# A Strassen-Winograd stage with its products reordered and its high part multiplied against both halves of z at once

## The chip, the cores and the metric

The kernel runs on one core of one Trainium2 chip. The metric is the device time of one execution in microseconds (us). A profiled execution has, beside its time, a span: from its first to its last recorded instruction. Engine names below: TensorE (PE in the profile, its weight loads PEld), VectorE (DVE), ScalarE (ACT), GpSimd (POOL) and SyncE, whose queue SP (SPq) issues every DMA of this kernel.

## The reference

x is 2048x512 and adj is 2048x2048, both float32. With n(.) the degree normalisation, the reference computes

```
a = (adj + adj.T) * 0.5 + eye           # then rows and columns scaled by deg**-0.5
y = (adj @ n(a)) @ x
out = layernorm(x + y, axis=-1)         # no gain, no bias, eps 1e-5
```

## The kernel before

**The two stages.** The first stage forms z = n(a) @ x in sixteen panels of 128 rows; its matmuls are 128x128 by 128x512. The second forms adj @ z. Here adj is cut into 2x2 quarters and z into 2x2 quarters (upper and lower rows, left and right 256 columns), and the seven products of Strassen's scheme in Winograd's form replace eight. Both stages split each float32 operand in a high and a low part and add three matmuls: high by high, high by low, low by high (`passes`, L567 to L569).

**The second stage.** It runs over eight pairs: pair i holds the row blocks i and i+8 of adj, 128 rows each. The four quarters of a pair arrive transposed as tiles a11, a12, a21, a22 (128x1024 each, from a scratch tensor in DRAM). VectorE makes four sums of them, s1 = a21+a22, s2 = s1-a11, s4 = a12-s2, s3 = a11-a21 (`side_sum`, L1086); s3 is written over a21. For each of the seven products, in the order of the list PRODUCTS, ScalarE copies the high part into one of four ring buffers (`side_high`, L832) and VectorE subtracts it from the tile to leave the low part in place (`side_low`, L1093). TensorE then does 8 chunks of three 128x256 matmuls into one of four PSUM accumulators (`multiply2`), some products going on top of what an accumulator already holds. After each product VectorE adds the accumulator to a quarter of the row blocks of x (`add_product`, L1106). So a product's place in the list is a slot: slot s of pair i is "after product s", counted from 0.

**VectorE's order** is written out by hand at the end of the program: in slot s it adds product s, then at s = 3 turns one more half panel (below), at s = 1 to 4 makes a sum for the next pair, at s = 5 and 6 takes the statistics of a finished row block (L1111, L1116), and makes the low part of the product four further on.

**Normalising.** GpSimd makes the reciprocal deviation (`rstd_of`, L554 to L559), ScalarE subtracts the mean and scales (`normalise`, L837, L840), SP stores. The last pair's rows are normalised by VectorE.

**Turning.** adj's rows have to be transposed for the second stage. VectorE transposes half panels in 32x32 blocks (`turn`, L998), SP loads them before (`load_strips`, L400) and stores them to the scratch after (`keep_turned`, L406). There are 32 such halves; 26 are done in the first stage, and the last six one in each of the pairs 0 to 5, in a single late buffer.

**SP's order** in the second stage is, for each i: load the four tiles of pair i+1 (`load_side`, L416, four DMAs each, order a21, a22, a11, a12, each behind the product that frees its buffer), store the rows of pair i-1, load x for pair i+1, then

```
if LATE + i < 2 * NB:
    keep_turned(LATE + i)            # waits for the turn of pair i
if LATE + i + 1 < 2 * NB:
    load_strips(LATE + i + 1)
```

All of it is one queue in program order, so the loads of pair i+2 stand behind the turn of pair i.

**At the seam** the last panel of z is finished after TensorE's first stage: ScalarE scales it, GpSimd makes three differences (`z_difference`, L518), ScalarE and VectorE split them (L797, L972).

Of the kernel before, what the change touches and what calls it, by code (L numbers as in the profile page):

```python
def build(nc, x, adj, out):
# [44 lines left out]
    PRODUCTS = [("a11", B11), ("s1", T1), ("s2", T2), ("s4", B22), ("s3", T3), ("a12", B21), ("a22", T4)]  # L46
# [12 lines left out]
    with ctx:  # L59
# [48 lines left out]
        turned_late = at("turned_late", [P, CB, 2, P], F32, w_hi_at + SLOT)  # L108
        strips = [at(f"strips{e}", [P, NS, 2, P], F32, early_at + (1 + e) * SLOT) for e in range(2)]
        turned = [at(f"turned{e}", [P, CB, 2, P], F32, early_at + (3, 0)[e] * SLOT) for e in range(2)]  # L110
        zs_at = early_at + 4 * SLOT
        z_top = at("z_top", [P, D], F32, zs_at)[:]
        z_bot = at("z_bot", [P, D], F32, zs_at + D * F)[:]
# [22 lines left out]


# [46 lines left out]
        acc_x = [ps[:, 0, 0:H], ps[:, 1, 0:H]]  # L184
        acc_y, acc_z = ps[:, 2, 0:H], ps[:, 3, 0:H]
# [51 lines left out]
        s_sum = sem("sum_made")  # L237
        s_hi2 = sem("hi2_ready")
# [3 lines left out]
        s_c = sem("product_added")  # L242
        s_stat = sem("stats_made")
# [110 lines left out]
        SUMS = ["s1", "s2", "s4", "s3"]  # L354

        def low_of(j):
            i, (name, _) = j // 7, PRODUCTS[j % 7]
            return side_r[i % 2]["a11_lo" if name == "a11" else name]
# [5 lines left out]
        LAST = 7 * PAIRS  # L364

        @block.sync
        def _(sp):
# [40 lines left out]
            def load_side(i, name):  # L408
                e, (row2, half) = i % 2, (int(name[1]) - 1, int(name[2]) - 1)
                done = {"a11": 1, "a12": 6, "a21": 5, "a22": 7}[name]  # L410
                if i >= 2:
                    sp.wait_ge(s_mm2, 7 * (i - 2) + done)
                    if name in ("a11", "a22"):
                        sp.wait_ge(s_sum, 4 * (i - 2) + 4)
# [62 lines left out]
        def _(pool):  # L477
# [50 lines left out]

            pool.wait_ge(s_cb, main_parts(NB))
# [31 lines left out]
            for q in range(2 * PAIRS):  # L561
                rstd_of(q)

        @block.tensor
        def _(pe):
# [146 lines left out]
            def multiply2(i, s):  # L712
                j, (_, b) = 7 * i + s, PRODUCTS[s]
                acc = (acc_x[i % 2], acc_z, acc_x[i % 2], acc_z, acc_x[i % 2], acc_y, acc_x[i % 2])[s]
                seen = (7 * (i - 1), 7 * (i - 1) + 4, 7 * i + 1, 7 * i + 2, 7 * i + 3, 7 * (i - 1) + 6, 7 * i + 5)[s]
                pe.wait_ge(s_lo2, j + 1)
                if seen > 0:
                    pe.wait_ge(s_c, seen)
                hi, lo = ring[j % RING], low_of(j)
                for c in range(HK):  # L720
                    if i == 0 and c == HK - 1:
                        pe.wait_ge(s_zl, 4 * c + (1 if b == B11 else 2 if b == T1 else 3 if b in (B21, B22) else 4))
                    last = passes(acc, hi[:, KK[c]], lo[:, KK[c]], z_part(c, b, 1, 0)[:, 0], z_part(c, b, 1, 1)[:, 0],
                                  s in (0, 1, 5) and c == 0, c == HK - 1, s in (2, 3, 4, 6))
# [8 lines left out]
        def _(act):  # L733
# [86 lines left out]
            def side_high(j):  # L820
# [7 lines left out]
                if name in SUMS:  # L828
                    act.wait_ge(s_sum, 4 * i + SUMS.index(name) + 1)
                else:  # L830
                    act.wait_ge(s_raw[name][i % 2], 64 * (i // 2 + 1))
                nc.scalar.activation(ring[j % RING], raw_of(j), ACT.Copy).then_inc(s_hi2, 1)  # L832

# [45 lines left out]
            side_high(2)  # L879
# [3 lines left out]
            z_high(HK - 1, B21, 2, blocks(z_bot, 2))  # L883
            side_high(3)
            act.wait_ge(s_zd, 4 * HK)
            z_high(HK - 1, T2, 3, z_part(HK - 1, T2, 3, 1, False))
            for j in range(RING, LAST):
                side_high(j)
                if j % 7 == 3 and j > 7:
                    normalise(2 * (j // 7) - 2)  # L890
                if j % 7 == 4 and j > 7:
                    normalise(2 * (j // 7) - 1)

        @block.vector
        def _(dve):
# [167 lines left out]
            def side_sum(i, n):  # L1063
                f, e, name = side_f[i % 2], i % 2, SUMS[n]
                loaded = 64 * (i // 2 + 1)
                if name == "s1":
                    dve.wait_ge(s_raw["a21"][e], loaded)
                    dve.wait_ge(s_raw["a22"][e], loaded)
                    if i >= 2:
                        dve.wait_ge(s_mm2, 7 * (i - 2) + 2)  # L1070
# [6 lines left out]
                elif name == "s4":  # L1077
# [4 lines left out]
                else:  # L1082
                    a, b, op = f["a11"], f["a21"], ALU.subtract
                if n > 0:
                    dve.wait_ge(s_sum, 4 * i + n)
# [9 lines left out]
            def add_product(i, s):  # L1095
                e, j = i % 2, 7 * i + s
                r, h = ((0, 0), (1, 1), (0, 1), (0, 1), (1, 1), (0, 0), (1, 0))[s]
# [74 lines left out]
```

## Time and profile before

| what | value |
|---|---|
| time, median of 3 runs | 394.67 us (394.19 to 395.78) |
| profiled execution | 395.9 us, span 394.1 us, granted clock 0.999 |
| TensorE busy | 380.3 us, 97% of the span, 2457 matmuls |
| VectorE busy | 311.8 us, 79% |
| ScalarE busy | 170.9 us, 43% |
| GpSimd busy | 120.0 us, 30% |
| DMA | 80.15 MB, 203 GB/s mean |

The profiled execution took 1.2 us more than the median of the runs, and 1.8 us of its time lie outside the span. Busy time of TensorE counts a matmul until its modelled end, and neighbours overlap; what a matmul costs in a row of them is the distance between two starts. The second stage takes from about 222.7 us to the end.

### The profile page before, as it was taken

What the parts mean: (1) busy time and instruction counts of PE and PEld (TensorE: products, weight loads), DVE (VectorE), ACT (ScalarE), POOL (GpSimd) and SP (SyncE); (2) the same over time, 40 slices, a digit from 0 to 9 for tenths busy, and PEclk for the clock granted to TensorE, in tenths of its full rate; (3) what the DMA queues carried; (4) which work ended last, traced back from release to release, by engine and by line L of the source; (5) the groups of instructions that cost most, each with busy time, mean ns of one, the idle gap of its engine ahead of it and who ended that gap; (6) DMA issues with size and microseconds to landing.
All of it is one profiled execution on the core that took longest, in us unless ns stands there. A gap on an engine that the chain in (4) does not pass through costs nothing.

```text
span 394.1 us, 6771 instructions
## 1 busy us (share of the span) xinstructions
PE 380.3 (97%) x2457; PEld 343.5 (87%) x2457; DVE 311.8 (79%) x514; ACT 170.9 (43%) x254; POOL 120.0 (30%) x162
## 2 busy tenths in 40 slices
PE   8989999999999999999999977999999999999994
PEld 7877887888888888888888877999999999999994
DVE  1677888887766779977765789998989999999744
ACT  1655445533344444534342442545363636354520
POOL 1155755632223245524221120404040404040301
PEclk9999999999999999999999999999999999999999
DMA  7999865467364776677777694859595769564001
GB/s 219 343 343 346 229 214 176 142 201 243 111 213 130 248 261 211 222 245 241 258 267 195 176 238 139 232 193 231 188 229 191 212 205 223 191 181 140 28 27 55
DMA packets 69009, 80.15 MB, mean 203 GB/s; under 512 B 6256, under 2 KB 55280, under 8 KB 68976
## 3 DMA queue, kind: packets, MB, share of 16 engines
q1 hardware_dynamic: 68976, 79.72, 67.0%
q8 instruction: 20, 0.33, 0.3%
q14 instruction: 13, 0.11, 0.1%
HBM read 58.72 MB, written 20.97 MB: 202 GB/s over the span
## 4 chain that ended last, share of the span: by engine, by line
PE 73%; DVE 11%; DMA 6%; issue 5%; SPq 3%; ACT 1%; POOL 0%; POOLq 0%; DVEq 0%; ACTq 0%
PE ps L567 21%; PE ps L569 21%; PE ps L568 21%; DMA turned_rows<-turned 5%; PE ps L603 4%; DVE turned L998 3%; PE ps L611 2%; PE ps L573 2%; SPq L400 2%; SPq L416 1%; DVE s L1086 1%; DMA a<-turned_rows 1%; DVE store_lo L968 1%; DVE store_lo L972 1%; PE ps L584 1%
## 5 line engine op out<-in xcount | busy, mean ns | idle before, releaser
L567 PE MATMUL ps<-store_lo,ring 128*128 128x256 f32 x328 | 93.0, 284 | 4.0 <-DVE xy L1106 4.0
L568 PE MATMUL ps<-store_lo,ring 128*128 128x256 f32 x328 | 92.8, 283 | 0.0
L567 PE MATMUL ps<-u_hi,w_hi 128*128 128x512 f32 x176 | 69.6, 396 | 0.0
L569 PE MATMUL ps<-u_hi,store_lo 128*128 128x512 f32 x176 | 68.5, 389 | 0.0
L568 PE MATMUL ps<-u_lo,w_hi 128*128 128x512 f32 x176 | 68.5, 389 | 0.0
L567 PEld LDWEIGHTS ps<-store_lo,ring 128*128 128x128 f32 x328 | 62.9, 192 | 4.6 <-DVE a_r L1093 2.9
L998 DVE STREAM_TRANSPOSE turned<-strips 128x512 f32<-128x512 f32 x52 | 52.3, 1087 | 17.2 <-DMA turned_rows<-turned 16.9
L568 PEld LDWEIGHTS ps<-store_lo,ring 128*128 128x128 f32 x328 | 63.0, 192 | 0.0
L554 POOL TENSOR_SCALAR minus_mean<-mean_var 128x1 f32<-128x1 f32 x14 | 15.5, 1106 | 108.6 <-DVE mean_var L1116 108.6
L832 ACT ACTIVATE ring<-s 128x1024 fp32r<-128x1024 f32 x24 | 25.5, 1061 | 47.3 <-PE ps L569 41.8
L832 ACT ACTIVATE ring<-a 128x1024 fp32r<-128x1024 f32 x32 | 33.6, 1055 | 25.5 <-PE ps L569 20.9
L569 PE MATMUL ps<-store_lo,a_r 128*128 128x256 f32 x152 | 43.0, 283 | 0.0
L569 PE MATMUL ps<-store_lo,s_r 128*128 128x256 f32 x152 | 43.0, 283 | 0.0
L787 ACT ACTIVATE w_hi<-store 128x512 fp32r<-128x512 f32 x40 | 22.2, 620 | 39.1 <-PE ps L569 32.0
L569 PEld LDWEIGHTS ps<-u_hi,store_lo 128*128 128x128 f32 x176 | 33.0, 188 | 7.0
L567 PEld LDWEIGHTS ps<-u_hi,w_hi 128*128 128x128 f32 x176 | 33.1, 188 | 6.5
L568 PEld LDWEIGHTS ps<-u_lo,w_hi 128*128 128x128 f32 x176 | 33.1, 188 | 6.3
L568 PE MATMUL ps<-z_early_r,ring 128*128 128x256 f32 x120 | 34.0, 283 | 0.0
L567 PE MATMUL ps<-z_early_r,ring 128*128 128x256 f32 x120 | 34.0, 283 | 0.0
L1106 DVE TENSOR_TENSOR xy<-ps,xy 128x256 f32<-128x256 f32 x56 | 23.5, 420 | 12.2 <-PE ps L569 12.1
L1093 DVE TENSOR_TENSOR a_r<-a,ring 128x1024 fp32r<-128x1024 f32 x24 | 29.4, 1223 | 4.3 <-ACT ring L832 3.4
L968 DVE TENSOR_TENSOR store_lo<-store,w_hi 128x512 fp32r<-128x512 f32 x31 | 24.9, 850 | 7.1 <-ACT w_hi L787 7.1
(124 smaller groups left out, 825.4 us busy)
## 6 DMA issues: line engine op xcount, KB each, us to landing
a<-turned_rows SPq DMA_DIRECT2D x128, 128.0 KB, 3.2
strips<-adj SPq DMA_DIRECT2D x104, 128.0 KB, 3.0
turned_rows<-turned SPq DMA_DIRECT2D x26, 512.0 KB, 3.6
u_x<-x SPq DMA_DIRECT2D x16, 256.0 KB, 4.4
xy<-x SPq DMA_DIRECT2D x16, 256.0 KB, 2.9
out<-xy SPq DMA_DIRECT2D x16, 256.0 KB, 3.6
lots_s<-adj SPq DMA_DIRECT2D x13, 256.0 KB, 4.4
strips_late<-adj SPq DMA_DIRECT2D x24, 128.0 KB, 3.2
```

What stands on the lines that cost most here:

```text
L400: sp.dma_start(strips_of(h)[S * s:S * s + S].rearrange("p u g c -> p u (g c)"), a_strips[m, e, s]).then_inc(s_strip[e], 16)
L554: nc.gpsimd.tensor_scalar(minus_mean[:, j:j + 1], mean_var[:, j, 0:1], -1.0, None, ALU.mult).then_inc(s_mean, 1)
L567: nc.tensor.matmul(out_, hi, mov_hi, start=first, stop=False, skip_group_check=onto)
L568: nc.tensor.matmul(out_, hi, mov_lo, start=False, stop=False, skip_group_check=onto)
L569: return nc.tensor.matmul(out_, lo, mov_hi, start=False, stop=last, skip_group_check=onto)
L603: last = nc.tensor.transpose(tp[bank_of(k, i)][:, b - b0], src[:, 0], ident[:])
L787: nc.scalar.activation(hi_of(n)[:, CB * c:CB * c + CB], store[:, CB * c:CB * c + CB, REST[n] - 1], ACT.Copy).then_inc(s_hi, 1)
L832: nc.scalar.activation(ring[j % RING], raw_of(j), ACT.Copy).then_inc(s_hi2, 1)
L968: nc.vector.tensor_tensor(store_lo[:, tiles, REST[n] - 1], store[:, tiles, REST[n] - 1], hi_of(n)[:, tiles], ALU.subtract).then_inc(s_lo, 1)
L998: nc.vector.transpose(turned_of(h)[:, :, g].rearrange("p t (q u) -> p u t q", u=NS), strips_of(h)[:, :, g].rearrange("p u (t b) -> p u t b ...
L1093: nc.vector.tensor_tensor(low_of(j), raw_of(j), ring[j % RING], ALU.subtract).then_inc(s_lo2, 1)
L1106: nc.vector.tensor_tensor(y, acc, y, ALU.add).then_inc(s_c, 1)
```

## The change

PRODUCTS is reordered: the raw tile a12 comes second and s1 fourth, s4 sixth. The late turn goes from slot 3 to slot 5 ("behind the sixth"). A chunk's high-by-high and high-by-low matmuls, which share their weights, become one 128x512 matmul against the high and the low half of z side by side (`z_both`); its right half, the cross part, is accumulated in the other 256 columns of the PSUM bank. ScalarE copies that cross half out (`keep_cross`) and GpSimd adds it to x (`add_cross`). The very last product keeps the three 256-column matmuls. The sum s3 goes from VectorE to GpSimd (`third_sum`). ScalarE normalises two slots later, and statistics move by one slot or stay. The loads of a12 wait for product 2 instead of 6, those of a22 no longer for the sums. The core of it:

```diff
-    PRODUCTS = [("a11", B11), ("s1", T1), ("s2", T2), ("s4", B22), ("s3", T3), ("a12", B21), ("a22", T4)]
+    PRODUCTS = [("a11", B11), ("a12", B21), ("s2", T2), ("s1", T1), ("s3", T3), ("s4", B22), ("a22", T4)]
...
-        acc_x = [ps[:, 0, 0:H], ps[:, 1, 0:H]]
-        acc_y, acc_z = ps[:, 2, 0:H], ps[:, 3, 0:H]
+        acc_x = [ps[:, 0], ps[:, 1]]
+        acc_y, acc_z = ps[:, 2], ps[:, 3]
...
+            def third_sum(i):
+                f = side_f[i % 2]
+                pool.wait_ge(s_sum, 3 * i + 2)
+                nc.gpsimd.tensor_tensor(f["s3"], f["a11"], f["a21"], ALU.subtract).then_inc(s_s3, 1)
...
             for n in range(len(REST)):
                 c, top, bottom = parts_after(n)
+                if n == len(REST) - 1:
+                    third_sum(0)
...
+            def add_cross(i, s):
+                e, j = i % 2, 7 * i + s
+                r, h = PLACES[s]
+                kept = LAST - 3 if j == LAST - 1 else j
+                pool.wait_ge(s_cp, kept + 1)
+                pool.wait_ge(s_c, kept + 1)
+                pool.wait_ge(s_x2[e], 32 * (i // 2 + 1))
+                y = xy[e][:, r, h * H:h * H + H]
+                nc.gpsimd.tensor_tensor(y, cross[:, kept % 4], y, ALU.add).then_inc(s_cx, 1)
...
+            for i in range(PAIRS):
+                add_cross(i, 0)
+                if i > 0:
+                    rstd_of(2 * i - 1)
+                for s in range(1, 3):
+                    add_cross(i, s)
+                if i + 1 < PAIRS:
+                    third_sum(i + 1)
+                for s in (3, 4, 5, 6) if i < PAIRS - 1 else (3, 4, 6, 5):
+                    add_cross(i, s)
+                rstd_of(2 * i)
...
+                acc = (acc_x[i % 2], acc_y, acc_x[i % 2], acc_z, acc_x[i % 2], acc_z, acc_x[i % 2])[s]
+                seen = (7 * (i - 1), 7 * (i - 1) + 2, 7 * i + 1, 7 * (i - 1) + 6, 7 * i + 3, 7 * i + 4, 7 * i + 5)[s]
                 pe.wait_ge(s_lo2, j + 1)
                 if seen > 0:
                     pe.wait_ge(s_c, seen)
+                    pe.wait_ge(s_cp, seen)
...
+                    if c > 0:
+                        nc.tensor.matmul(acc[:, 0:H], lo[:, KK[c]], z_part(c, b, 1, 0)[:, 0], start=False, stop=False,
+                                         skip_group_check=True)
+                    last = nc.tensor.matmul(acc, hi[:, KK[c]], z_both(c, b), start=not onto and c == 0,
+                                            stop=c == HK - 1, skip_group_check=onto)
...
+            def keep_cross(i, s):
+                j = 7 * i + s
+                if j >= 4:
+                    act.wait_ge(s_cx, j - 3)
...
+                act.wait_ge(s_c, j + 1)
+                acc = (acc_x[i % 2], acc_y, acc_x[i % 2], acc_z, acc_x[i % 2], acc_z, acc_x[i % 2])[s]
+                nc.scalar.activation(cross[:, j % 4], acc[:, H:D], ACT.Copy).then_inc(s_cp, 1)
...
             for j in range(RING, LAST):
                 side_high(j)
-                if j % 7 == 3 and j > 7:
+                if j > RING:
+                    keep_cross((j - RING) // 7, (j - RING) % 7)
+                if j % 7 == 5 and j > 7:
                     normalise(2 * (j // 7) - 2)
-                if j % 7 == 4 and j > 7:
+                if j % 7 == 6 and j > 7:
                     normalise(2 * (j // 7) - 1)
...
-                before = {3: 3, 4: 2, 5: 1}.get(s)
+                before = {1: 1, 4: 4, 5: 3}.get(s)
                 if before:
-                    dve.wait_ge(s_c, 7 * i + before)
+                    dve.wait_ge(s_cx, 7 * i + before)
...
             for i in range(PAIRS):
                 for s in range(7):
                     if 7 * i + s >= 2:
                         add_product(i, s)
-                    if s == 3 and turns:
+                    if s == 5 and turns:
+                        if i == 0:
+                            dve.wait_ge(s_mm2, 2)
                         turn_some(1)
-                    if 1 <= s <= 4 and i + 1 < PAIRS:
+                    if 1 <= s <= 3 and i + 1 < PAIRS:
                         side_sum(i + 1, s - 1)
...
+                    side_low(7 * i + s + RING)
+                    if i == PAIRS - 1 and s >= 5:
                         statistics(2 * i + s - 5)
-                    side_low(7 * i + s + RING)
+                    elif i < PAIRS - 1 and s == 6:
+                        statistics(2 * i)
+                    if i > 0 and s == 0:
+                        statistics(2 * i - 1)
```

## Rows read from the trace of the kernel before

**Rows 1.** Busy time by stretch: start:end, length, then engines, clock, DMA share, GB/s.
```profile
222.70:244.70 22.00, 17.96 (x147) 17.44 (x146) 20.82 (x23) 10.28 (x11) 3.72 (x3) 1.00 0.67 174
244.70:388.70 144.00, 144.00 (x1200) 143.81 (x1199) 125.68 (x165) 67.02 (x74) 33.05 (x43) 1.00 0.60 172
```
**Rows 2.** VectorE's waits, 244 to 388 us: total, times, longest.
```profile
DVE xy L1106 <- PE ps L569: 12.1, 20, 2.5
```
**Rows 3.** Timeline of TensorE, second stage: start, length, engine, line, operation.
```profile
300.11 0.28 PE L568 MATMUL ps<-store_lo,ring 128*128 128x256 f32 x1
300.23 0.28 PE L569 MATMUL ps<-store_lo,a_r 128*128 128x256 f32 x1
```
**Rows 4.** Timeline of TensorE, first stage, matmuls of 512 columns.
```profile
180.19 0.39 PE L569 MATMUL ps<-u_hi,store_lo 128*128 128x512 f32 x1
180.41 0.39 PE L567 MATMUL ps<-u_hi,w_hi 128*128 128x512 f32 x1
```
**Rows 5.** Timeline of VectorE, from one sum s4 to the next.
```profile
281.64 1.21 DVE L1086 TENSOR_TENSOR s<-a,s 128x1024 f32<-128x1024 f32 x1
...
284.24 1.20 DVE L1086 TENSOR_TENSOR a<-a,a 128x1024 f32<-128x1024 f32 x1
285.36 1.20 DVE L1093 TENSOR_TENSOR s_r<-s,ring 128x1024 fp32r<-128x1024 f32 x1
286.49 0.41 DVE L1106 TENSOR_TENSOR xy<-ps,xy 128x256 f32<-128x256 f32 x1
286.93 0.69 DVE L1111 BATCH_NORM_STATS2 stats<-xy 128x6 f32<-128x512 f32 x1
...
287.86 1.19 DVE L1093 TENSOR_TENSOR s_r<-s,ring 128x1024 fp32r<-128x1024 f32 x1
...
294.05 1.22 DVE L1086 TENSOR_TENSOR s<-a,a 128x1024 f32<-128x1024 f32 x1
...
299.88 2.08 DVE L998 STREAM_TRANSPOSE turned_late<-strips_late 128x512 f32<-128x512 f32 x2
301.80 1.21 DVE L1086 TENSOR_TENSOR s<-a,s 128x1024 f32<-128x1024 f32 x1
```
**Rows 6.** Timeline of SP's queue behind the turn of 299.88.
```profile
301.99 0.33 SPq L406 DMA_DIRECT2D turned_rows<-turned_late  x1
...
304.99 0.59 SPq L416 DMA_DIRECT2D a<-turned_rows  x1
```
**Rows 7.** Timeline of SP's queue, sixteen loads of tiles issued without a wait.
```profile
225.31 8.06 SPq L416 DMA_DIRECT2D a<-turned_rows  x16
```
**Rows 8.** DMAs of the scratch tensor, from issue to landing.
```profile
DMA to landing us min/median/max: 2.5/3.3/5.0
```
**Rows 9.** Timeline of VectorE: three subtractions and a transpose while GpSimd makes differences.
```profile
160.62 3.30 DVE L968 TENSOR_TENSOR store_lo<-store,w_hi 128x512 fp32r<-128x512 f32 x3
163.84 1.10 DVE L998 STREAM_TRANSPOSE turned<-strips 128x512 f32<-128x512 f32 x1
```
**Rows 10.** Timeline of GpSimd: one difference beside those, one alone.
```profile
163.45 1.07 POOL L518 TENSOR_TENSOR store<-z_bot,store 128x256 f32<-128x256 f32 x1
...
205.50 0.74 POOL L518 TENSOR_TENSOR store<-z_bot,store 128x256 f32<-128x256 f32 x1
```
**Rows 11.** Groups by line and form: busy us, mean ns of one, idle before.
```profile
L968 DVE TENSOR_TENSOR store_lo<-store,w_next 128x512 fp32r<-128x512 f32 x3 | 1.9, 684 | 0.0
L489 POOL TENSOR_TENSOR col_acc<-col_acc,store 128x1024 f32<-128x1024 f32 x1 | 2.4, 2385 | 2.6 <-DVE u_lo L959 2.6
L797 ACT ACTIVATE store_lo<-store 128x256 fp32r<-128x256 f32 x8 | 3.4, 419 | 2.3 <-POOL store L518 2.3
L745 ACT ACTIVATE store<-ps 128x384 f32<-128x384 f32 x10 | 4.8, 485 | 2.7 <-PE ps L611 2.7
```
**Rows 12.** Timeline of VectorE, the first sum for the second pair.
```profile
234.54 1.22 DVE L1086 TENSOR_TENSOR s<-a,a 128x1024 f32<-128x1024 f32 x1
```
**Rows 13.** Timeline of VectorE, the last add of a product.
```profile
388.75 0.42 DVE L1106 TENSOR_TENSOR xy<-ps,xy 128x256 f32<-128x256 f32 x1
```

More of the change, by code:

```diff
@@ L112, in build @@
         z_top = at("z_top", [P, D], F32, zs_at)[:]
+        cross = at("cross", [P, 4, H], F32, zs_at)
         z_bot = at("z_bot", [P, D], F32, zs_at + D * F)[:]
@@ L135, in z_part, with z_both @@
             return of.rearrange("p (n h a) c -> p n h a c", n=n, h=2)[:, :, h]
+        def z_both(c, b):
+            if c < ON_FLY and b in (B11, B21, B22):
+                return z_early_r[:, Z_PLACE[c], (B11, B21, B22).index(b)]
+            if c < ON_FLY:
+                p, q = REST[c], b - T1
+            elif b in (T2, T3, T4):
+                p, q = KK[c] + HK, b - T2
+            else:
+                p, q = KK[c], (B11, T1, B21, B22).index(b)
+            return store_lo[:, CB * q:CB * q + CB, p - 1]
         def slot_pair(name, where):
@@ L409, in load_side @@
                 e, (row2, half) = i % 2, (int(name[1]) - 1, int(name[2]) - 1)
-                done = {"a11": 1, "a12": 6, "a21": 5, "a22": 7}[name]
+                done = {"a11": 1, "a12": 2, "a21": 5, "a22": 7}[name]
                 if i >= 2:
                     sp.wait_ge(s_mm2, 7 * (i - 2) + done)
-                    if name in ("a11", "a22"):
-                        sp.wait_ge(s_sum, 4 * (i - 2) + 4)
+                    if name == "a11":
+                        sp.wait_ge(s_s3, i - 1)
                 for t in range(CB):
@@ L559, in rstd_of @@
                 nc.gpsimd.tensor_tensor(rstd[:, j:j + 1], var_eps[:, j:j + 1], mhalf[:], ALU.pow).then_inc(s_rstd, 1)
-            for q in range(2 * PAIRS):
-                rstd_of(q)
+            def add_cross(i, s):
[18 more added lines that the diff above has]
+                rstd_of(2 * i)
+            rstd_of(2 * PAIRS - 1)
         @block.tensor
@@ L722, in multiply2 @@
                         pe.wait_ge(s_zl, 4 * c + (1 if b == B11 else 2 if b == T1 else 3 if b in (B21, B22) else 4))
-                    last = passes(acc, hi[:, KK[c]], lo[:, KK[c]], z_part(c, b, 1, 0)[:, 0], z_part(c, b, 1, 1)[:, 0],
-                                  s in (0, 1, 5) and c == 0, c == HK - 1, s in (2, 3, 4, 6))
+                    if j == LAST - 1:
+                        last = passes(acc[:, 0:H], hi[:, KK[c]], lo[:, KK[c]], z_part(c, b, 1, 0)[:, 0],
+                                      z_part(c, b, 1, 1)[:, 0], False, c == HK - 1, True)
+                        continue
+                    if c > 0:
[3 more added lines that the diff above has]
+                                            stop=c == HK - 1, skip_group_check=onto)
+                    if c == 0:
+                        nc.tensor.matmul(acc[:, 0:H], lo[:, KK[c]], z_part(c, b, 1, 0)[:, 0], start=False, stop=False,
+                                         skip_group_check=True)
                 last.then_inc(s_mm2, 1)
@@ L828, in side_high @@
                 if name in SUMS:
-                    act.wait_ge(s_sum, 4 * i + SUMS.index(name) + 1)
+                    act.wait_ge(s_sum, 3 * i + SUMS.index(name) + 1)
+                elif name == "s3":
+                    act.wait_ge(s_s3, i + 1)
                 else:
@@ L1076, in side_sum @@
                     a, b, op = f["s1"], f["a11"], ALU.subtract
-                elif name == "s4":
+                else:
                     dve.wait_ge(s_raw["a12"][e], loaded)
@@ L1081, in side_sum @@
                     a, b, op = f["a12"], f["s2"], ALU.subtract
-                else:
-                    a, b, op = f["a11"], f["a21"], ALU.subtract
                 if n > 0:
-                    dve.wait_ge(s_sum, 4 * i + n)
+                    dve.wait_ge(s_sum, 3 * i + n)
                 nc.vector.tensor_tensor(f[name], a, b, op).then_inc(s_sum, 1)
@@ L1110, in statistics @@
                 dve.wait_ge(s_c, 7 * i + (6 if r == 0 else 7))
+                dve.wait_ge(s_cx, 7 * i + (7 if r == 1 or i == PAIRS - 1 else 6))
                 nc.vector.bn_stats(stats[:, r], xy[i % 2][:, r]).then_inc(s_stat, 1)
```

43 lines of the change are left out of this document (29 added, 14 removed).

## The prediction

> **What bounds the kernel now.** I read the busy times by stretch first, then the waits, then the timelines of the engines over one pair, SP's queue last. In the second stage, past its first 22 us, TensorE is busy for all of 144.00 us at granted clock 1.00, while VectorE is busy 125.68 of 144 [rows 1] and has idled 12.1 us for TensorE [rows 2]. So the stage is paced by the starts of matmuls. One of 256 columns follows the last after 0.12 us [rows 3], so a product of 24 is 2.88 us and a pair of seven 20.16 us, which is also the distance from one sum s4 to the next [rows 5]. VectorE is the near second. From start to start a subtraction or sum of 1024 elements takes 1.13 us (284.24, 285.36, 286.49), an add 0.44 ahead of statistics and 0.34 else, taken as 0.37, a statistics pair 0.93 (286.93 to 287.86), a turn 1.92 (299.88 to 301.80) [rows 5]. A pair has 11 sums and low parts, 7 adds, 2 statistics and a turn: 12.43 + 2.59 + 1.86 + 1.92 = 18.8 us, which leaves 1.4 us of slack.
>
> **TensorE's gain.** Matmuls of 512 columns follow each other after 0.22 to 0.23 us [rows 4]. With 0.1200 for 256 columns and 0.2267 for 512 (three starts apart: 0.68 us in the same timeline) a chunk goes from 0.360 to 0.347 us. 55 products of 8 chunks save 440 times 13.3 ns = 5.9 us. A product becomes 2.773 us, a pair 19.41 us. All of it counts only while TensorE sets the pace.
>
> **The late turn in SP's queue.** The turn's two transposes take 2.08 us [rows 5]; SP's store of it goes out 2.11 us after the turn began (299.88 to 301.99), then four strip loads, and the first load of a21 5.11 us after the turn's start [rows 6]. Sixteen tile loads without a wait take 8.06 us, 0.504 each [rows 7]; a22 is the second name, so its last load starts 7 x 0.504 = 3.53 later, at 8.64, and lands after another 3.3 (2.5 to 5.0) [rows 8]. So s1, which needs a22, can start about 12.0 us after the turn did (11.2 to 13.7). Before, the turn started at 279.72 (299.88 less a period) and s1 at 294.05 [rows 5], 14.3 later: covered. After, the turn stands in slot 5 and s1 still in slot 1 of the next pair, three products on: 3 x 2.773 = 8.3 us. The loads' own waits don't matter any more, as SP comes to them later than the products that free the buffers. So VectorE, which works in order, stands 3.7 us at s1 in each of the pairs 1 to 6. Behind s1 are queued the adds, which TensorE's next products on the same accumulators wait for, one product later; that is less cover than the 3.7 us.
>
> **VectorE's cycle.** From s1 to the next turn it does three sums, four low parts and four adds: 7 x 1.13 + 4 x 0.37 = 9.4 us. TensorE's path between them is as long: s1, a low part, add 2 and its copy (about 3.1), products 4 and 5 (5.55), the add. With 12.0 us from turn to s1 the cycle is 21.4 us, over the 20.16 of before, with nothing else counted. The five other instructions between turn and s1 (low parts, adds, statistics: some 6.3 us behind 2.08) fit in the 12.0.
>
> **GpSimd's new work.** s3 leaves VectorE (1.13 us less a pair) and comes to GpSimd, with seven adds of 256 elements. Does that cost VectorE? Three subtractions of 512 elements, each 684 ns alone [rows 11], so 1.9 us in a row, took 3.30 beside GpSimd's differences of 256 [rows 9]: 1.4 us for two whole collisions and a part of a third, about 0.5 each. GpSimd's op took 1.07 instead of 0.74 [rows 10]. So each stands while the other runs. The transpose behind them kept its 1.10 us beside the next difference (163.84 and 163.45 [rows 9, 10]); adds from PSUM and statistics, which like it read one operand of SBUF, are taken as free too. Placing them: the copy of the cross half is 0.42 to 0.49 us by ScalarE's nearest rows, of 256 and of 384 elements [rows 11], hidden, as ScalarE is busy 67.02 of 144 us [rows 1]. Copy 2 is ready during s2, so GpSimd's add goes in between s2 and the low part behind it, 0.5 us lost. Add 3's falls between s4 and its low part, 0.5 us. Adds 0, 1, 4, 5 and 6 fall beside PSUM adds, statistics, turns or the wait for a22: nothing. s3 on GpSimd takes 2.39 us (the 1024-element add [rows 11]) and comes right after cross add 2, in front of s4: about 2.15 us of holding (2.39 less the 0.24 by which 0.74 exceeds the 0.5 lost), of which add 3 covers 0.35: 1.8 us lost. Sum 2.8 us a pair; bounds 0 and 7 x 0.5 + 2.4 = 5.9. I take 2.8, since the order of the two queues is known here. The cycle becomes 12.0 + 9.4 + 2.8 = 24.2 us.
>
> No row has a 1024-element op of GpSimd meeting a VectorE op with two SBUF inputs. The Trainium skill, "SBUF — State Buffer", Who interferes with whom, says that such an instruction of VectorE and a GpSimd instruction that reads SBUF exclude each other for the whole instruction. By it s3 costs nearly its full 2.4 us where VectorE has such work queued; were the port merely shared, half would go and the cycle be near 23. The 0.5 us of the 256-element ops is nearer to the first.
>
> **The seam.** `third_sum(0)` stands in GpSimd's queue ahead of the last three differences of z, and VectorE's low parts meet it: some 2.15 us. One sum less gives 1.13 back, one collision takes 0.5. The first s1 for the second pair moves from 234.54 [rows 12] to about 236.1 (234.5 to 237).
>
> **The end.** In the last pair the statistics at slot 5 wait for copy and cross add of product 5 (0.42 + 0.74 + about 0.2), and the last add stands behind them, until then just in time: 1.35 us more. The last add was at 388.75 [rows 13], 5.35 before the span's end.
>
> **The sum.** First s1 236.1; turn 12.2 later, 248.3; five cycles of 24.2, 369.3; last s1 12.0 later, 381.3. From there product 6 of pair 6 can start when add 4 and its copy are done: 6 x 1.13 + 3 x 0.37 + 2.8 + 0.5 = 11.2, at 392.5; with it 395.3. The last pair has no sums and no turn, so TensorE paces it: 6 x 2.773 + 2.88 = 19.5, to 414.8. End 5.35 + 1.35 + 0.05: span 421.6. The profiled execution before had 1.8 us outside its span: 423.4, and was 1.2 over the median: 422.2, so 422.
>
> **Rivals.** (1) GpSimd's work costs VectorE little; the turn's chain alone decides. For it: at each collision something without two SBUF inputs may stand beside it. Against: the 3.30 us. Without any loss: s1 at 235.6, turn at 245.0, five cycles of 21.4, 352.0, s1 364.0, TensorE then 3.1 + 3 x 2.773 to 375.4, last pair 394.9, end 401.7; as above 402.3. In between lies any partial loss.
> (2) Faster: SP's chain is shorter than counted and s1 finds a22 there, while VectorE, at 17.7 us a pair after losing one sum, has 1.7 us for collisions. Then 395.9 - 5.9 + 1.35 - 1.2 = 390.2. It decides from the point where a22 lands within 8.3 us of the turn's start. Against it: the store and four strip loads alone put the first load at 5.11, and the fastest landing still gives 11.2.
> (3) In between, 393 to 397: turn and s1 closer to 10 us and few collisions, a cycle of 10 + 9.4 + 0.7 = 20.1, that of before, and the end's 1.35: about 396.
> (4) TensorE, idle two times some 2.3 us a pair, falls to the lower of its two clock levels (1.2 of 2.4 GHz); then products of over 5 us set the pace and the time goes far over 432. Against: in the first 22 us of the stage it was busy 17.96 of 22.00 at granted clock 1.00 [rows 1], the same 80% as here.
>
> **How the numbers follow.** Forecast (415 to 432) 0.58; rival 1 and partial collisions (402 to 415) 0.27; faster 0.05; in between 0.03; over 432, by rival 4 or by landings of 5.0 us (six times 1.7 = 10 us more) 0.07. Range 402 to 432. What a measurement can't tell from no change is 0.5%. Faster 0.05, same 0.03, slower 0.92.
>
> **What would show it.** Right: VectorE's sum s1 waits 3 to 4 us for the DMA of a tile in six pairs; turns stand 23 to 26 us apart; TensorE has two gaps of about 2 us a pair, ended by ScalarE's copies; a low part and s4 of up to 3 us beside GpSimd's s3; matmul starts at 0.12 and 0.227 us. Wrong: no wait of VectorE for the tiles, or TensorE without gaps.

## The result and the profile after

The changed kernel takes 427.6 us (median of 4 runs, 426.97 to 428.54) beside 394.45 us for the kernel before on the same chip (4 runs, 394.19 to 395.78). The ratio is 1.0835 [1.0802, 1.0868]. Forecast were 422 us, range 402 to 432. The profiled execution took 426.97 us, its span 425.1; clock 0.978.

TensorE's busy share falls from 97% to 91% of the span, though its busy time rises by 7.2 us: there are stretches at a lower clock, in which matmuls last longer. The other 23.8 of the 31 us that the span has grown by are gaps. The PEclk row is new in its eights: before, the second stage ran at 1.00 throughout [rows 1].

```profile
PE 387.5 (91%) x2017; PEld 325.2 (76%) x2017; DVE 325.3 (77%) x506; ACT 188.3 (44%) x309; POOL 195.4 (46%) x226
...
PEclk9999999999999999999999898999898999989999
```

By stretch (start:end, length; then TensorE, its weight loads, VectorE, ScalarE, GpSimd, granted clock, DMA share, GB/s), the second stage of after answers to [rows 1]. TensorE, there busy for all of 144.00 us, is now idle for 21.6 of 168.70. The two short stretches are 3.4 us each, ahead of and behind 266.30.

```profile
249.90:418.60 168.70, 147.06 (x792) 124.48 (x790) 132.87 (x155) 82.59 (x123) 95.65 (x98) 0.96 0.55 150
262.90:266.30 3.40, 2.87 (x9) 2.52 (x10) 3.40 (x4) 2.92 (x5) 2.94 (x2) 0.52 0.52 168
266.30:269.70 3.40, 3.40 (x21) 3.01 (x20) 3.40 (x2) 1.19 (x2) 3.25 (x2) 0.98 0.41 154
```

What the engines wait for from 222 to 426 us (total, times, longest) has turned round against [rows 2]: there VectorE stood for TensorE, here it stands for the tiles that SP loads behind the turn, and TensorE stands for ScalarE's copies.

```profile
DVE s L1163 <- DMA a<-turned_rows: 16.6, 7, 4.1
PE ps L779 <- ACT cross L906: 26.1, 16, 2.9
```

VectorE's timeline over one cycle (start, length, engine, line, operation; in brackets idle time before and what ended it) stands beside [rows 5]. From turn to turn it is 24.86 us; in the kernel before, a pair was 20.16.

```profile
272.35 2.03 DVE L1077 STREAM_TRANSPOSE turned_late<-strips_late 128x512 f32<-128x512 f32 x2
...
284.96 1.23 DVE L1163 TENSOR_TENSOR s<-a,a 128x1024 f32<-128x1024 f32 x1 [3.60 <-DMA a<-turned_rows]
286.10 1.22 DVE L1170 TENSOR_TENSOR s_r<-s,ring 128x1024 fp32r<-128x1024 f32 x1
...
287.57 1.22 DVE L1163 TENSOR_TENSOR s<-s,a 128x1024 f32<-128x1024 f32 x1
288.70 1.77 DVE L1170 TENSOR_TENSOR a_r<-a,ring 128x1024 fp32r<-128x1024 f32 x1
290.39 0.41 DVE L1185 TENSOR_TENSOR xy<-ps,xy 128x256 f32<-128x256 f32 x1
290.73 3.08 DVE L1163 TENSOR_TENSOR s<-a,s 128x1024 f32<-128x1024 f32 x1
293.73 1.75 DVE L1170 TENSOR_TENSOR a_lo_r<-a,ring 128x1024 fp32r<-128x1024 f32 x1
...
297.21 2.04 DVE L1077 STREAM_TRANSPOSE turned_late<-strips_late 128x512 f32<-128x512 f32 x2
```

GpSimd's timeline beside it shows what each long instruction met: cross add 2 beside the low part of 288.70, s3 beside s4, cross add 3 beside the low part of 293.73.

```profile
288.21 1.18 POOL L596 TENSOR_TENSOR xy<-cross,xy 128x256 f32<-128x256 f32 x1 [5.35 <-ACT cross L906]
289.34 3.38 POOL L552 TENSOR_TENSOR a<-a,a 128x1024 f32<-128x1024 f32 x1
292.69 1.72 POOL L596 TENSOR_TENSOR xy<-cross,xy 128x256 f32<-128x256 f32 x1
```

Sum s4, issued at 290.73, ended at 293.81, which is 1.09 us after s3 ended (289.34 + 3.38 = 292.72). An undisturbed sum takes 1.22, so VectorE did next to none of s4 while s3 ran. That agrees with the Trainium skill, "SBUF — State Buffer", Who interferes with whom, that the two exclude each other for a whole instruction.

SP's queue behind the turn of 272.35 is the sequence of [rows 6, 7]: store, four strip loads, sixteen tile loads. The last line is the DMAs of the scratch tensor, from issue to landing, as in [rows 8].

```profile
274.41 0.33 SPq L426 DMA_DIRECT2D turned_rows<-turned_late  x1
274.78 2.60 SPq L420 DMA_DIRECT2D strips_late<-adj  x4
277.42 7.72 SPq L436 DMA_DIRECT2D a<-turned_rows  x16
```
```profile
DMA to landing us min/median/max: 2.5/3.6/6.0
```

TensorE's timeline shows a stretch at half clock up to 266.35: what follows a 256 column matmul starts 0.21 us later, what follows one of 512 columns 0.43. Then comes the undisturbed spacing of 0.12 and 0.23. A product that had waited for a copy stands below them.

```profile
264.21 0.42 PE L777 MATMUL ps<-store_lo,a_r 128*128 128x256 f32 x1
264.42 0.63 PE L779 MATMUL ps<-store_lo,ring 128*128 128x512 f32 x1
264.85 0.41 PE L777 MATMUL ps<-store_lo,a_r 128*128 128x256 f32 x1
...
266.97 0.28 PE L777 MATMUL ps<-store_lo,a_r 128*128 128x256 f32 x1
267.09 0.39 PE L779 MATMUL ps<-store_lo,ring 128*128 128x512 f32 x1
267.32 0.28 PE L777 MATMUL ps<-store_lo,a_r 128*128 128x256 f32 x1
...
288.28 0.47 PE L779 MATMUL ps<-store_lo,ring 128*128 128x512 f32 x1 [2.45 <-ACT cross L906]
```

At the end (VectorE's timeline), the statistics wait for GpSimd's add of product 5 and the last add comes 1.37 us after the last matmul's end (418.4 us); in [rows 13] it stands without a wait.

```profile
417.45 0.69 DVE L1191 BATCH_NORM_STATS2 stats<-xy 128x6 f32<-128x512 f32 x1 [1.40 <-POOL xy L596]
...
419.77 0.42 DVE L1185 TENSOR_TENSOR xy<-ps,xy 128x256 f32<-128x256 f32 x1
```

### The profile page after: what moved, and what is told of

Its sections match the earlier page's. It is cut to its first block, busy times and chain, and to the rows that moved or that the text cites. A ratio compares the mean times of both kernels' runs of the same rounds, so it can differ in the third digit from the quotient of the medians.

```text
span 425.1 us, 6123 instructions
## 1 busy us (share of the span) xinstructions
PE 387.5 (91%) x2017; PEld 325.2 (76%) x2017; DVE 325.3 (77%) x506; ACT 188.3 (44%) x309; POOL 195.4 (46%) x226
## 4 chain that ended last, share of the span: by engine, by line
PE 61%; DVE 15%; issue 11%; DMA 6%; SPq 5%; ACT 1%; POOL 1%; POOLq 0%; DVEq 0%; ACTq 0%
PE ps L614 13%; PE ps L616 13%; PE ps L615 13%; PE ps L779 8%; DMA a<-turned_rows 6%; DVE s L1163 6%; SPq L436 4%; PE ps L777 3%; PE ps L650 3%; DVE xy L1185 2%; PE ps L658 2%; PE ps L620 2%; DVE a_lo_r L1170 2%; SPq L420 1%; DVE a_r L1170 1%
## 5 line engine op out<-in xcount | busy, mean ns | idle before, releaser
L779 PE MATMUL ps<-store_lo,ring 128*128 128x512 f32 x320 | 121.5, 418 | 25.3 <-ACT cross L906 25.3
L596 POOL TENSOR_TENSOR xy<-cross,xy 128x256 f32<-128x256 f32 x56 | 61.8, 1104 | 77.3 <-ACT cross L906 77.3
L779 PEld LDWEIGHTS ps<-store_lo,ring 128*128 128x128 f32 x320 | 62.5, 199 | 42.5 <-DVE s_r L1170 15.9
L906 ACT ACTIVATE cross<-ps 128x256 f32<-128x256 f32 x55 | 20.9, 379 | 59.0 <-DVE xy L1185 57.0
L779 PE MATMUL ps<-z_early_r,ring 128*128 128x512 f32 x120 | 44.7, 400 | 1.2 <-ACT cross L906 0.7
L893 ACT ACTIVATE ring<-a 128x1024 fp32r<-128x1024 f32 x32 | 33.7, 1054 | 19.7 <-PE ps L779 12.6
L777 PE MATMUL ps<-store_lo,a_r 128*128 128x256 f32 x126 | 38.4, 305 | 0.0
L777 PE MATMUL ps<-store_lo,s_r 128*128 128x256 f32 x136 | 38.0, 279 | 0.0
L1170 DVE TENSOR_TENSOR s_r<-s,ring 128x1024 fp32r<-128x1024 f32 x24 | 29.9, 1245 | 2.7 <-ACT ring L893 2.7
L509 POOL TENSOR_TENSOR col_acc<-col_acc,store 128x128 f32<-128x128 f32 (+8 forms) x19 | 20.5, 1077 | 23.3 <-DVE u_lo L1038 17.9
L552 POOL TENSOR_TENSOR a<-a,a 128x1024 f32<-128x1024 f32 x8 | 26.1, 3256 | 8.6 <-DVE s L1163 8.6
```

The lines of the kernel that those rows point to most:

```text
L552: nc.gpsimd.tensor_tensor(f["s3"], f["a11"], f["a21"], ALU.subtract).then_inc(s_s3, 1)
L596: nc.gpsimd.tensor_tensor(y, cross[:, kept % 4], y, ALU.add).then_inc(s_cx, 1)
L777: nc.tensor.matmul(acc[:, 0:H], lo[:, KK[c]], z_part(c, b, 1, 0)[:, 0], start=False, stop=False, skip_group_check=True)
L779: last = nc.tensor.matmul(acc, hi[:, KK[c]], z_both(c, b), start=not onto and c == 0, stop=c == HK - 1, skip_group_check=onto)
L1170: nc.vector.tensor_tensor(low_of(j), raw_of(j), ring[j % RING], ALU.subtract).then_inc(s_lo2, 1)
```

## The experiments

The theory was the prediction's: the turn three products ahead of s1 makes the chain store, strips, tiles the path (12 us), and GpSimd's new work adds 2.8 us to the rest of VectorE's cycle. The rivals were that one of the two alone does it, or that the new matmuls or copies are at fault. Ratios are to the kernel before, which took 394.5 to 396.0 us beside them, with 95% intervals.

### The late turn alone, in the kernel before

```
-                    if s == 3 and turns:
+                    if s == 5 and turns:
```


> The kernel before with one thing changed: the late turn goes from slot 3 to slot 5. My theory: the chain alone costs. 12.6 us from turn to s1, then four sums, four low parts and four adds, 8 x 1.13 + 4 x 0.37 = 10.5: cycle 23.1 us instead of 20.16, six times 2.9 = 17.6: about 412 us (406 to 416). Rival (the wait at s1 is covered by VectorE's 1.4 us of slack and by the ring of four high parts, and what is slow is only GpSimd's work): within 394 to 398.

Measured: 415.13 us, 1.0472 [1.0423, 1.052]. The chain alone costs 19 us. VectorE's waits for tiles (222 to 412 us, then one of them in the timeline) are those of after; two more waits of s1, 7.8 us together, carry no releaser.

```profile
DVE s L1086 <- DMA a<-turned_rows: 18.0, 5, 4.7
```
```profile
281.34 1.22 DVE L1086 TENSOR_TENSOR s<-a,a 128x1024 f32<-128x1024 f32 x1 [4.14 <-DMA a<-turned_rows]
```

The turns stood 23.76, 23.21, 23.88, 24.07 and 23.11 us apart. The second and the last are the 23.1 expected, at clock 1.00; the other three each hold a stretch at half clock, mean 0.93, and are up to 1 us longer.

### The wide matmul alone

Edit: the kernel before with the 512-column matmul, its cross half added to nothing.

```
-                    last = passes(acc, hi[:, KK[c]], lo[:, KK[c]], z_part(c, b, 1, 0)[:, 0], z_part(c, b, 1, 1)[:, 0],
-                                  s in (0, 1, 5) and c == 0, c == HK - 1, s in (2, 3, 4, 6))
...
+                    last = nc.tensor.matmul(acc, hi[:, KK[c]], z_both(c, b), start=not onto and c == 0,
+                                            stop=c == HK - 1, skip_group_check=onto)
...
-                nc.vector.tensor_tensor(y, acc, y, ALU.add).then_inc(s_c, 1)
+                nc.vector.tensor_tensor(y, acc[:, 0:H], y, ALU.add).then_inc(s_c, 1)
```


> The kernel before with the one matmul of 512 columns for high by high and high by low; its cross half is left in PSUM and added to nothing, so that part of the result is left out, and ScalarE and GpSimd get no new work. My theory: TensorE still sets the pace, a product is 2.773 us instead of 2.88, and VectorE's 18.8 us a pair stay under 19.4: 56 x 8 x 13.3 ns = 6.0 us less than before, of which the start of the stage may keep 1: 5 to 6 us less, about 390. Rival (VectorE, at 18.8 of 19.4, or the wait for add 4 in front of product 6 becomes the bound): 0 to 3 us less.

Measured: 391.58 us, 0.9885 [0.9861, 0.991], 4.4 us less and not the 5.9 of the prediction's term. The five steady pairs by stretch show why:

```profile
246.40:344.50 98.10, 98.10 (x561) 85.29 (x560) 93.22 (x121) 49.95 (x55) 23.80 (x30) 1.00 0.76 212
```

TensorE is busy throughout at clock 1.00, and a pair takes 98.10 / 5 = 19.62 us, a chunk 0.350. In alternation a 512 column matmul occupies 0.233 and a 256 column one 0.118, as in after's timeline above, against 0.2267 and 0.120 when each follows its like.

### The wide matmul and the copies

Edit: the same, with ScalarE's copy of each cross half, for which the next product on that accumulator waits; nothing is added on GpSimd.

```
+                    pe.wait_ge(s_cp, seen)
...
+                nc.scalar.activation(cross[:, j % 4], acc[:, H:D], ACT.Copy).then_inc(s_cp, 1)
```


> The run before plus ScalarE's copies of the cross half, for which TensorE waits before it uses an accumulator again; GpSimd adds nothing, so that part of the result is left out. My theory (the copies themselves are harmless, GpSimd's holds on VectorE are what hurts): from product 6 to the next, three products 8.4, VectorE from add 1 to add 4 9.7 with the turn, the copy 1.0: 19.3 us, just under TensorE's 19.4 a pair: within 2 us of the run without copies, 388 to 393. Rival (the copy behind ScalarE's high parts is on the path: add, copy, next product): 1 us or more a pair, 398 or over.

Measured: 392.52 us, 0.992 [0.9894, 0.9946]. The five pairs take 19.78 each, so with the copies and their waits a pair is 0.16 us longer:

```profile
247.10:346.00 98.90, 98.90 (x561) 85.34 (x560) 93.53 (x121) 60.52 (x90) 18.88 (x30) 1.00 0.75 209
```

### After, with the turn back in slot 3

```
-                    if s == 5 and turns:
+                    if s == 3 and turns:
```


> The changed kernel with its late turn back in slot 3; nothing else is different. My theory (the 33 us are the late turn's chain through SP's queue, 12.6 us from turn to s1, plus GpSimd's s3 and cross adds holding VectorE back): s1 finds its tiles loaded, since slot 3 is five products of 2.77 us = 13.9 us ahead of it, and GpSimd's s3 now falls beside the turn, which reads one operand of SBUF, so its 1.8 us are hidden too. VectorE then needs 17.7 + 1.0 to 1.5 us a pair, under TensorE's 19.4: about 391 us (388 to 396). Rival A (the chain decides, but s3 still costs its 1.8 us in front of s4): 17.7 + 2.8 = 20.5 a pair, about 398. Rival B (the chain is not the cause, GpSimd's work alone is): no less than 415.

Measured: 416.53 us, 1.0513 [1.0453, 1.0573]. The theory missed by 25 us, although s3 fell beside the turn as expected. In VectorE's timeline s4 is 0.74 us longer than alone and the low part 0.55:

```profile
285.58 2.04 DVE L1077 STREAM_TRANSPOSE turned_late<-strips_late 128x512 f32<-128x512 f32 x2
287.45 1.95 DVE L1163 TENSOR_TENSOR s<-a,s 128x1024 f32<-128x1024 f32 x1
289.32 1.76 DVE L1170 TENSOR_TENSOR a_lo_r<-a,ring 128x1024 fp32r<-128x1024 f32 x1
291.00 0.41 DVE L1185 TENSOR_TENSOR xy<-ps,xy 128x256 f32<-128x256 f32 x1
```

What had been left out is the way from that last add on: ScalarE copies its cross half, and TensorE's product 6 waits for the copy (TensorE's timeline):

```profile
292.03 0.72 PE L779 MATMUL ps<-store_lo,ring 128*128 128x512 f32 x1 [2.06 <-ACT cross L906]
```

Product 6 and the two behind it lead to add 1 of the next cycle, add 1 stands in VectorE's queue ahead of seven long instructions and add 4, and add 4 leads to product 6 again. Add 1 was at 279.49, add 4 at 291.00: 11.5 us, of which the turn is 1.87 and the holds 0.55 + 0.74 + 0.55. With three products and the copy this closed loop is 21.9 us, longer than the 19.62 that TensorE's seven products take by themselves. And behind TensorE's gap of 2.06 us stood a stretch at half clock, as in the last three of the five cycles; these took 23.43 to 23.48, and the 21.9 above is a cycle without one. Neither is in a sum of one engine's durations.

### After, with the store behind the tile loads

Edit, in SP's loop: the turn stays late, but SP issues the tile loads of the pair first (the added lines come right behind them).

```
+                if 1 <= i < 2 * NB - LATE:
+                    keep_turned(LATE + i - 1)
+                    load_strips(LATE + i)
...
-                if LATE + i < 2 * NB:
+                if LATE + i == 2 * NB - 1:
                     keep_turned(LATE + i)
-                if LATE + i + 1 < 2 * NB:
-                    load_strips(LATE + i + 1)
```


> The changed kernel with the late turn left in slot 5, but in SP's queue its store and the next strip loads stand behind the next pair's tile loads instead of ahead of them. My theory: VectorE no longer waits for a tile at s1, while s3 on GpSimd still stands in front of s4: VectorE 17.7 + 2.8 to 3.3 = 20.5 to 21.0 us a pair against 24.9 now, six cycles of about 4.1 less: about 402 us (396 to 408). Rival A (GpSimd's work costs VectorE nothing, the chain is all): TensorE's 19.4 a pair, about 391. Rival B (the chain is not the cause): about 427, unchanged.

Measured: 415.52 us, 1.0495 [1.0428, 1.0563]. The waits for tiles were gone but for 1.2 us in all, and yet only 12 of the 33 us came back. The loop of the last experiment closes in numbers here. VectorE's timeline has add 1, the low part held by s3, add 4; TensorE's has product 6:

```profile
278.24 0.42 DVE L1186 TENSOR_TENSOR xy<-ps,xy 128x256 f32<-128x256 f32 x1 [0.25 <-POOL xy L597]
...
285.68 3.42 DVE L1171 TENSOR_TENSOR a_lo_r<-a,ring 128x1024 fp32r<-128x1024 f32 x1
...
289.72 0.42 DVE L1186 TENSOR_TENSOR xy<-ps,xy 128x256 f32<-128x256 f32 x1 [0.61 <-POOL xy L597]
```
```profile
290.76 0.47 PE L780 MATMUL ps<-store_lo,ring 128*128 128x512 f32 x1 [2.04 <-ACT cross L907]
```

Three products 8.46 (268.91 to 277.37), add 1 after 0.87, add 4 after 11.48, product 6 after 1.04: 21.85 us. The turns stood 21.4, 21.84, 21.89, 23.12 and 21.85 us apart; the 23.12 holds a stretch at half clock.

### The same, with GpSimd's instructions cut short

Edit to the kernel of the last experiment: the cross adds and s3 on GpSimd work on one column, so all waits and copies stay and most of the output of these two steps is left out.

```
-                nc.gpsimd.tensor_tensor(f["s3"], f["a11"], f["a21"], ALU.subtract).then_inc(s_s3, 1)
+                nc.gpsimd.tensor_tensor(f["s3"][:, 0, 0:1], f["a11"][:, 0, 0:1], f["a21"][:, 0, 0:1], ALU.subtract).then_inc(s_s3, 1)
...
-                nc.gpsimd.tensor_tensor(y, cross[:, kept % 4], y, ALU.add).then_inc(s_cx, 1)
+                nc.gpsimd.tensor_tensor(y[:, 0:1], cross[:, kept % 4, 0:1], y[:, 0:1], ALU.add).then_inc(s_cx, 1)
```


> The kernel with the store behind the tile loads (415.5 us), with GpSimd's cross adds and its s3 cut to one column each, so the rest of these sums is left out; every wait and copy stays. My theory: what is left of the 20 us over the kernel before is GpSimd holding VectorE up between add 1 and add 4 (3.7 us a pair: the low parts behind s2 and s4 and s4 itself), after which product 6 comes late. Without the holds add 1 to add 4 takes 7.8 us, the loop three products + 7.8 + copy is 17.6, and TensorE sets the pace at 19.4: about 391 (388 to 396). Rival (the copies and the extra waits between the engines cost, not the holds): over 405.

Measured: 394.39 us, 0.995 [0.9931, 0.9968]. A pair takes 97.80 / 5 = 19.56 us, TensorE busy throughout:

```profile
245.40:343.20 97.80, 97.80 (x561) 85.26 (x560) 88.06 (x116) 60.49 (x90) 46.96 (x70) 1.00 0.75 210
```

So the 21 us that were left are the time in which GpSimd's instructions run, none of it the order of waits by itself. Cutting them short takes away two things: the holds on VectorE, and VectorE's waits for cross adds such as the 0.61 above, 4.3 us in all in the kernel of the last experiment. The two were not measured apart.

### After, with GpSimd's instructions cut short

Edit: the same two lines in the changed kernel, its turn and store as they are; the same output is left out.

> The changed kernel, turn in slot 5 and SP's order as changed, with GpSimd's cross adds and its s3 cut to one column each, so the rest of these sums is left out. It is the chain of the late turn with no holds on VectorE. My theory: 12.6 us from turn to s1 as before, then 9.4 from s1 to the turn: cycle 22.0 us instead of 24.9 with the holds and 19.6 without the chain (394.4 us): 394.4 + 6 x 2.4 = 409 us (405 to 412). Rival (holds and chain overlap, so that without holds the chain is covered by VectorE's slack): 400 or less.

Measured: 417.73 us, 1.0546 [1.0505, 1.0587]. Expected were 409, so the chain costs more than my sum. Its turn to s1 was 12.6 to 12.9, once 13.6; from s1 to the turn it took 11.15 and not 9.4. VectorE's rows show the wait at s1, TensorE's the product that waited for a copy, and the stretch behind it has clock 0.50:

```profile
304.42 1.23 DVE L1163 TENSOR_TENSOR s<-a,a 128x1024 f32<-128x1024 f32 x1 [4.09 <-DMA a<-turned_rows]
...
315.59 1.10 DVE L1077 STREAM_TRANSPOSE turned_late<-strips_late 128x512 f32<-128x512 f32 x1
```
```profile
307.74 0.47 PE L779 MATMUL ps<-store_lo,ring 128*128 128x512 f32 x1 [2.62 <-ACT cross L906]
```
```profile
308.30:311.70 3.40, 3.40 (x13) 2.92 (x12) 3.40 (x4) 1.90 (x3) 1.73 (x3) 0.50 0.22 83
```

From first start to last end, one product there took 4.58 us, others 2.94 to 2.98, so the stretch costs 1.6 us, once a cycle; without it s1 to the turn would be 9.55. With the three ratios before this gives a square:

| | GpSimd cut short | GpSimd in full |
|---|---|---|
| store behind the tile loads | 0.995 | 1.0495 |
| store ahead of them, as in after | 1.0546 | 1.0835 |

By these ratios and 395 us, GpSimd's instructions alone (the holds and the waits for cross adds) make 22 us, the chain alone 24, both together 35 over the version with neither. They aren't additive: what the chain leaves of slack on TensorE's side, the holds on VectorE's partly fill, and the low clock then falls into time that VectorE needs anyway.

### After, with s3 on VectorE again

```
-                if i + 1 < PAIRS:
-                    third_sum(i + 1)
...
-                    if 1 <= s <= 3 and i + 1 < PAIRS:
+                    if 1 <= s <= 4 and i + 1 < PAIRS:
                         side_sum(i + 1, s - 1)
```


> The changed kernel with the sum s3 made by VectorE in slot 4 as before, GpSimd left with the cross adds; late turn in slot 5. My theory: the chain from turn to s1 stays at 12.6 us; from s1 to the turn 12.25 loses the 1.8 us that GpSimd's s3 held VectorE up and gains one sum of 1.13: cycle 24.2 instead of 24.9, six times 0.7 less: about 423 us (420 to 428), and s4 at 1.2 us instead of 3.1. Rival (GpSimd's s3 holds nothing up, the long s4 has another reason): one sum more a pair, about 434, with s4 still near 3 us.

Measured: 429.56 us, 1.0854 [1.079, 1.0918]: not to be told from after. VectorE's rows show that the hold did go, s4 being 1.21 us again; but s3 and one more collision came in its place:

```profile
293.94 1.21 DVE L1154 TENSOR_TENSOR s<-a,s 128x1024 f32<-128x1024 f32 x1
...
297.07 0.42 DVE L1176 TENSOR_TENSOR xy<-ps,xy 128x256 f32<-128x256 f32 x1 [0.25 <-PE ps L770]
297.41 1.22 DVE L1154 TENSOR_TENSOR a<-a,a 128x1024 f32<-128x1024 f32 x1
298.55 1.76 DVE L1161 TENSOR_TENSOR a_r<-a,ring 128x1024 fp32r<-128x1024 f32 x1
```

1.86 saved; 1.13 for s3, 0.55 for the low part and 0.25 of waiting added: 1.93. In three of the five cycles the 0.25 did not occur, and s1 to the turn took 12.05 us against 12.25 in after; from turn to s1 it took 12.5 to 13.3. The step that I had left out is that GpSimd's adds move with the rest and hit something else.

### The store behind the loads, and s3 beside the turn

Edit to the kernel with the store behind the tile loads: s3 after cross add 4, so that it runs beside the turn, and s3 of the first pair behind the last differences of z.

```
                 for s in range(1, 3):
                     add_cross(i, s)
+                for s in (3, 4):
+                    add_cross(i, s)
                 if i + 1 < PAIRS:
                     third_sum(i + 1)
-                for s in (3, 4, 5, 6) if i < PAIRS - 1 else (3, 4, 6, 5):
+                for s in (5, 6) if i < PAIRS - 1 else (6, 5):
                     add_cross(i, s)
```


> The kernel with the store behind the tile loads (415.5 us), all of the work done, with GpSimd's s3 issued after cross add 4 instead of 2, so that it falls beside the turn of slot 5, and the first s3 behind the last differences of z. My theory: add 1 to add 4 keeps two holds of 0.55, 8.9 us, loop 19.0; VectorE 17.7 + 1.1 + about 0.6 of s3 that outlasts the turn = 19.4: TensorE's 19.4 or just over: 390 to 396, the seam 1 to 2 us shorter. Rival A (s3 costs its 2.2 us wherever it runs): VectorE 21 a pair, 404 or over. Rival B (TensorE's short gaps bring the granted clock down and add to it): 398 to 402.

Measured: 401.74 us, 1.0145 [1.0117, 1.0173]. That is 6 us above the 390 to 396 expected, but of the 21 us that GpSimd's instructions had cost, 14 are back. The five steady pairs by stretch, then add 1 and a low part beside a GpSimd instruction:

```profile
248.70:350.00 101.30, 99.74 (x561) 85.33 (x560) 97.34 (x116) 61.81 (x91) 84.54 (x71) 1.00 0.72 203
```
```profile
275.89 0.42 DVE L1187 TENSOR_TENSOR xy<-ps,xy 128x256 f32<-128x256 f32 x1 [0.55 <-POOL xy L595]
...
288.71 1.92 DVE L1172 TENSOR_TENSOR s_r<-s,ring 128x1024 fp32r<-128x1024 f32 x1
```

VectorE is busy 97.34 of 101.30, TensorE 99.74: a pair is 20.26 us, 0.7 over the one with GpSimd cut short. The last pair with a turn takes 3.0 us more up to s1, which waited 2.9 us for a tile, as there the store has to go ahead of the next tile loads.

### The best of the parts

Edit to that kernel: the last late turn in slot 3 and GpSimd's s3 of that pair moved with it, cross add 1 ahead of a `rstd`, and the last two products in the old split form.

```
-                    if s == 5 and turns:
+                    if s == (3 if i == PAIRS - 3 else 5) and turns:
...
-                    if j == LAST - 1:
+                    if j >= LAST - 2:
```


> All of the work done: s3 beside the turn and the store behind the tile loads (401.7 us), and three more edits: the last late turn in slot 3, since its half is the one that still has to be stored ahead of the loads of the last pair (VectorE waited 2.9 us and pair 6 took 3.6 us too long); GpSimd's first cross add of a pair ahead of its work for the normalising (add 1 waited 0.54 us a pair for it, VectorE being the bound at 20.27); and the last two products, not one, with three matmuls (1.3 us at the end). My theory: 401.7 - 3.5 - 3 - 1.3 = 394 us (392 to 398), at or just under the kernel before. Rival (the holds only move to another place, and VectorE stays at 20.3 us a pair): 397 or over.

Measured: 399.65 us, 1.0096 [1.0069, 1.0123], over the 392 to 398 expected. Add 1's wait was gone and two others had come up in VectorE's timeline, one for ScalarE, which normalises later as it now waits for the later `rstd`, and one for GpSimd at add 4:

```profile
282.88 1.22 DVE L1176 TENSOR_TENSOR a_lo_r<-a,ring 128x1024 fp32r<-128x1024 f32 x1 [1.06 <-ACT ring L899]
284.74 0.42 DVE L1191 TENSOR_TENSOR xy<-ps,xy 128x256 f32<-128x256 f32 x1 [0.63 <-POOL xy L595]
```

A steady pair stayed at 20.4 us, 0.8 over the one with GpSimd cut short and already over the 20.16 of before. No version run here that does all the work beats the kernel before.

## Why the prediction was right or wrong, point by point

- **What bounds the stage.** Right: VectorE's order around s1 and the turn took the place of TensorE's starts, and the late turn and GpSimd's holds are both needed for the time (each alone gives about 1.05). TensorE had the two gaps a pair that ScalarE's copies end: 16, of 26.1 us in all.
- **TensorE's gain.** Mis-sized: 5.9 us forecast, 4.4 measured alone. The spacing was read from rows of like followed by like [rows 3, 4], while here the two widths alternate.
- **Turn to s1.** Forecast 12.0 us; measured 12.66, 12.61, 12.37, 12.59, 13.03, and 11.36 ahead of the last. The queue went as counted: from the turn's start to the first tile load 5.07 us (272.35 to 277.42), forecast 5.11, and seven sixteenths of the loads' 7.72, 3.4 us, to the eighth. What is left of 12.61 is 4.1 us for its landing, not the 3.3 of [rows 8]; the median of all was 3.6. The wait at s1 was forecast at 3.7 us in each of six pairs; it was 4.09, 3.60, 1.79, 2.03, 4.02 and 0.82. In the two cycles of 1.79 and 2.03, which began with TensorE at half clock, VectorE had already stood about 1.7 us for TensorE and ScalarE between turn and s1.
- **S1 to turn.** Forecast 12.2; measured 12.24 to 12.26, but for the first with 12.77. The three holds met what they were said to meet: 0.55, 1.86 and 0.53, forecast 0.5, 1.8 and 0.5.
- **The cycle.** Forecast 24.2, measured 24.90, 24.86, 24.63, 24.84, 25.29. Over five that is 124.5 and not 121.0: 3.5 us, the largest part of the miss; the five stretches from turn to s1 hold 3.3 of it.
- **The seam.** The stretch from the first sum to the first s1 for the second pair was to become 1.5 us longer; it went from 14.92 to 16.62 us, 1.7 longer. But its first sum began at 218.06 instead of 219.62, which I hadn't foreseen, so that s1 was at 234.68, not 236.1. That start differs as much between kernels with the same code up to it: 218.06 here, 218.64 with GpSimd cut short, 220.58 with the turn in slot 3.
- **The end.** Last s1 383.33 (forecast 381.3), product 6 395.71 (392.5: there s1 itself took 1.77 us, a collision not counted, and s2 waited 0.27 for a tile), last add 419.77. The two 1.35 and 5.35 us behind the products were 1.37 and 5.33. Span 425.1, forecast 421.6.
- **From the profile to the median.** Forecast was 1.2 us down; the profiled execution of after was 0.6 us under the median, so this term, which had no reason beyond one execution, makes 1.8 of the 5.6 us by which 422 fell short.
- **Rival 1's price.** Wrong: 402.3 forecast for the chain alone, 417.7 measured. TensorE's path from s1 to the turn, with the copy in it, was counted as 9.4 us, at full clock; it took 11.13 in the mean, 1.6 of it the stretch at half clock. The turn to s1 took 12.93 in the mean and not 12.0. Together that is 2.7 us a cycle.
- **Rivals 2 and 3.** Both rested on s1 finding its tile there or nearly so; it waited in every cycle, 0.8 to 4.1 us.
- **Rival 4.** Its mechanism came in part, and the argument against it, drawn from one stretch of [rows 1], failed. The clock fell to half for 3.41 us at 239.1, 263.0, 297.2, 321.1 and 372.3. It cost nothing visible in after: the two cycles with mean clock 1.00 took 24.86 and 25.29, the three with 0.92 to 0.95 took 24.63 to 24.90, since VectorE's path is the longer one.

The size of the whole was thus helped by one error hiding another: with the chain alone, the missing 1.6 us of low clock a cycle would have shown; with holds it fell into slack. The expectations for the turn in slot 3, the store behind the loads and GpSimd cut short in after missed by the same gap: sums of durations at full clock, where a loop over three engines, the clock, or both decide. The one for the best of the parts took a wait for gone that moved to another place.

What stays open: why the clock fell at some gaps and not at others, and what sets the first sum's start, which varies by 2.5 us between like kernels.

## What to carry to other kernels

When an instruction is moved later, walk the queue of the engine that issues its DMAs: everything behind it in program order moves too, and the distance to the first consumer in the new order has to be at least that chain (12.4 to 13.0 us against three products of 2.8 here). Work given to GpSimd isn't free for VectorE when both read SBUF with two operands: place it beside instructions with one, as the turn (1.0495 to 1.0145 by moving s3 alone, in all pairs). And price the loop over the engines, from a product through its adds and copies to the product that waits for them, not the busy time of one engine.

## What the runs showed of the hardware

- The granted clock of TensorE fell to half (0.50 to 0.52 in the stretches shown) five times in after, for 3.41 us each, in or up to 1.2 us behind gaps of 2.0 to 2.5 us, but not at each gap: in after not at gaps of 2.45 and 2.90 us, with the turn in slot 3 not at one of 3.62. Where TensorE's path set the cycle this cost 1.3 to 1.6 us a time (store behind the loads, turn in slot 3, GpSimd cut short in after), in after nothing visible.
- A 256 column add of GpSimd cost a VectorE instruction with two SBUF operands 0.53 to 0.57 us where the two met in full; 1024 columns cost 1.86 to 2.2. An add or turn beside them kept its 0.41 and 2.04.
- Matmuls of 512 and 256 columns in alternation occupy 0.233 and 0.118 us, 0.350 a chunk, and not 0.347.
